# A quarter of the split products taken whole, the identity made on chip, and the loads issued by one engine

## The edit

Items 4 to 7: the last of the four chunks of the first product is one matmul of unrounded float32 operands; the other three are split as before, so the second rounding and remainder of each item cover one chunk in place of two, and those of x three in place of four. The identity is computed by GpSimd (iota) and VectorE (is_equal); a copy of it is still loaded, later and into another tile, for the folds that VectorE takes of it. All w1 and w2 chunks are issued by SP, in another order; the indices' loads move from SP to GpSimd, those of the coefficients and of p1 from GpSimd to SP. In each item's list on TensorE, chunks 0 and 1 of the second product come ahead of the triangle's product.

```diff
+    SPLIT = C - 1
+    ROUNDED = (slice(0, 2), slice(2, SPLIT))
...
+        row_col = x2s[:, :].bitcast(I32)
+        table = ss[:, :]
...
-            sp.dma_start(ident, consts[:, 0:P]).then_inc(ident_in, 16)
-            load_w(2, w2, w2_raw, (0, 2))
-            load_w(1, w1, w1_raw, (1,))
-            for k, src in enumerate((idx1, idx2, idx3)):
-                sp.dma_start(idx_sb[0:1, k * B:(k + 1) * B], src.rearrange("(a n) -> a n", a=1)).then_inc(idx_in, 16)
-            load_w(1, w1, w1_raw, (2, 3))
+            load_w(1, w1, w1_raw, (0,))
+            load_w(2, w2, w2_raw, range(C))
+            load_w(1, w1, w1_raw, range(1, C))
+            sp.dma_start(coeff_sb[:, :], coeff.partition_broadcast(P)).then_inc(coeff_in, 16)
+            sp.dma_start(p1_in[:, :], b1).then_inc(p1_arrived, 16)
             for h, part in enumerate(HALVES):
                 sp.dma_start(w0t[:, part, :], ...).then_inc(w0_in[h], 16)
             load_x(0)
+            sp.dma_start(table, consts[:, 0:P]).then_inc(table_in, 16)
...
             def e_rest(b, h):
-                part = HALVES[h]
+                part = ROUNDED[h]
...
-            nc.gpsimd.memset(s_const[:, :], 0.0).then_inc(zeroed, 1)
+            nc.gpsimd.iota(row_col, [[1, P]], base=0, channel_multiplier=-1).then_inc(row_col_done, 1)
+            for k, src in enumerate((idx1, idx2, idx3)):
+                pool.dma_start(idx_sb[0:1, k * B:(k + 1) * B], src.rearrange("(a n) -> a n", a=1)).then_inc(idx_in, 16)
...
-            pool.dma_start(p1_in[:, :], b1).then_inc(p1_arrived, 16)
-            pool.dma_start(coeff_sb[:, :], coeff.partition_broadcast(P)).then_inc(coeff_in, 16)
...
             def first(b):
-                for c in range(C):
+                for c in range(SPLIT):
                     if c % 2 == 0:
                         pe.wait_ge(e_hi, 2 * (b - WHOLE) + c // 2 + 1)
                     pe.matmul(ps_a[b % 2][:, :], xh[:, c, :], eh[:, c, :], start=(c == 0), stop=False)
                     pe.matmul(ps_a[b % 2][:, :], xl[:, c, :], eh[:, c, :], start=False, stop=False)
-                for c in range(C):
+                pe.wait_ge(e_built, 2 * b + 2)
+                pe.wait_ge(x_last, b - WHOLE + 1)
+                for c in range(SPLIT, C):
+                    pe.matmul(ps_a[b % 2][:, :], xt[b % 2][:, c, :], raw[SLOT[b]][:, c, :], start=False, stop=False)
+                for c in range(SPLIT):
                     if c % 2 == 0:
                         pe.wait_ge(e_lo, 2 * (b - WHOLE) + c // 2 + 1)
-                    last = pe.matmul(ps_a[b % 2][:, :], xh[:, c, :], el[:, c, :], start=False, stop=(c == C - 1))
+                    last = pe.matmul(ps_a[b % 2][:, :], xh[:, c, :], el[:, c, :], start=False, stop=(c == SPLIT - 1))
...
+                second(b - 2, slice(0, 2))
                 low_turn(b - 2)
-                second(b - 2)
+                second(b - 2, slice(2, C))
                 ranks(b - 2)
...
             def x_keep(b):
-                    act.activation(xs[b % 2][0][:, :, :], t[:, :, :], ACT.Copy).then_inc(tr_hi["x"], 1)
+                    act.activation(xs[b % 2][0][:, 0:SPLIT, :], t[:, 0:SPLIT, :], ACT.Copy).then_inc(tr_hi["x"], 1)
+                    act.activation(xt[b % 2][:, SPLIT:C, :], t[:, SPLIT:C, :], ACT.Copy).then_inc(x_last, 1)
             def e_round(b, h):
-                part = HALVES[h]
+                part = ROUNDED[h]
...
-            act.dma_start(w1_raw[:, 0, :], w1[0:P, :]).then_inc(w_in[1][0], 16)
-            for c in (1, 3):
-                act.dma_start(w2_raw[:, c, :], w2[c * P:(c + 1) * P, :]).then_inc(w_in[2][c], 16)
...
             def x_rest(b):
-                dve.tensor_tensor(xs[b % 2][1][:, :, :], t[:, :, :], xs[b % 2][0][:, :, :].bitcast(F32),
+                dve.wait_ge(x_last, b - WHOLE + 1)
+                dve.tensor_tensor(xs[b % 2][1][:, 0:SPLIT, :], t[:, 0:SPLIT, :], xs[b % 2][0][:, 0:SPLIT, :].bitcast(F32),
                                   ALU.subtract).then_inc(free, 1)
...
-            dve.wait_ge(ident_in, 16)
-            dve.tensor_reduce(m16[:, :], ident.rearrange(...), AX.X, ALU.add).then_inc(fold_done, 1)
-            dve.tensor_reduce(fold16[:, :], ident.rearrange(...), AX.X, ALU.add)\
-               .then_inc(fold_done, 1)
-            dve.tensor_tensor(fold64[:, :], ident[:, 0:RANK], ident[:, RANK:P], ALU.add).then_inc(fold_done, 1)
+            dve.memset(s_const[:, :], 0.0).then_inc(blank, 1)
+            dve.wait_ge(row_col_done, 1)
+            dve.tensor_scalar(ident, row_col, 0, None, ALU.is_equal).then_inc(ident_done, 1)
+            dve.wait_ge(ident_done, 1)
             diagonal(1, 0, first_diag)
...
             dve.tensor_scalar(coeff2[:, :], coeff_sb[:, :], 2.0, None, ALU.mult).then_inc(coeff_ready, 1)
+            dve.wait_ge(table_in, 16)
+            (the two reductions and the addition above, now of table)
```

More of the change, by code:

```diff
@@ L135, in lora_stack_kernel @@
         ps_s = ps("ps_s", [P, D])
-        ident_in = sem("ident_in")
+        table_in = sem("table_in")
         coeff_in = sem("coeff_in")
@@ L154, in lora_stack_kernel @@
         out_sent = [sem(f"out_sent{i}") for i in range(2)]
+        blank = sem("blank")
+        row_col_done = sem("row_col_done")
+        ident_done = sem("ident_done")
         zeroed = sem("zeroed")
@@ L171, in lora_stack_kernel @@
         tr_hi = {g: sem(f"{g}_tr_hi") for g in ("g1", "p1", "x", "y", "g12", "u2", "u3")}
+        x_last = sem("x_last")
         e_hi = sem("e_hi")
@@ L366, in _ @@
             nc.gpsimd.memset(xts[:, 0:P], 0.0).then_inc(zeroed, 1)
-            pool.dma_start(p1_in[:, :], b1).then_inc(p1_arrived, 16)
-            pool.dma_start(coeff_sb[:, :], coeff.partition_broadcast(P)).then_inc(coeff_in, 16)
-            pool.wait_ge(zeroed, 3)
+            pool.wait_ge(zeroed, 2)
             for t in p1t:
@@ L372, in _ @@
                     nc.gpsimd.tensor_copy(t[:, :, g, :], xts[:, 0:P].rearrange("p (c r) -> p c r", c=C)).then_inc(zeroed, 1)
-            pool.wait_ge(ident_in, 16)
+            pool.wait_ge(ident_done, 1)
             for c in range(1, C):
@@ L486, in q1_sum @@
                 wait_taken(("p1", 0))
-                pe.wait_ge(zeroed, 7)
+                pe.wait_ge(zeroed, 6)
                 thrice(ps_s[:, :], [lambda d, t=t: t[:, d, :, :].rearrange("p g r -> p (g r)") for t in p1t],
@@ L642, in ranks @@
                     .then_inc(o_ready, 1)
-            pe.wait_ge(zeroed, 1)
+            pe.wait_ge(blank, 1)
             keep_busy(7)
-            pe.wait_ge(ident_in, 16)
+            pe.wait_ge(ident_done, 1)
             g1_turn(0)
@@ L857, in _ @@
             act.activation(xts[:, P:2 * P + 2], ps_s[:, R1:XR], ACT.Copy).then_inc(xts_done, 1)
-            act.wait_ge(zeroed, 7)
+            act.wait_ge(zeroed, 6)
             act.activation(xts[:, 0:P].rearrange("p (g r) -> p g r", r=R1)[:, 0::2, :],
@@ L984, in low_rest @@
                                          lw[b % 2][lows, :].bitcast(F32), ALU.add, ALU.subtract).then_inc(l_done, 1)
-            dve.wait_ge(ident_in, 16)
-            dve.tensor_reduce(m16[:, :], ident.rearrange("p (b r) -> p b r", r=R2), AX.X, ALU.add).then_inc(fold_done, 1)
-            dve.tensor_reduce(fold16[:, :], ident.rearrange("p (b r) -> p r b", r=R2), AX.X, ALU.add)\
-               .then_inc(fold_done, 1)
-            dve.tensor_tensor(fold64[:, :], ident[:, 0:RANK], ident[:, RANK:P], ALU.add).then_inc(fold_done, 1)
+            dve.memset(s_const[:, :], 0.0).then_inc(blank, 1)
+            dve.wait_ge(row_col_done, 1)
+            dve.tensor_scalar(ident, row_col, 0, None, ALU.is_equal).then_inc(ident_done, 1)
+            dve.wait_ge(ident_done, 1)
             diagonal(1, 0, first_diag)
@@ L1004, in _ @@
             dve.tensor_scalar(coeff2[:, :], coeff_sb[:, :], 2.0, None, ALU.mult).then_inc(coeff_ready, 1)
+            dve.wait_ge(table_in, 16)
+            dve.tensor_reduce(m16[:, :], table.rearrange("p (b r) -> p b r", r=R2), AX.X, ALU.add).then_inc(fold_done, 1)
+            dve.tensor_reduce(fold16[:, :], table.rearrange("p (b r) -> p r b", r=R2), AX.X, ALU.add)\
+               .then_inc(fold_done, 1)
+            dve.tensor_tensor(fold64[:, :], table[:, 0:RANK], table[:, RANK:P], ALU.add).then_inc(fold_done, 1)
             dve.wait_ge(fold_done, 3)
-            dve.wait_ge(zeroed, 7)
+            dve.wait_ge(blank, 1)
+            dve.wait_ge(zeroed, 6)
             dve.tensor_copy(s_const[:, R1:R1 + R2], fold16[:, :]).then_inc(scatter_done, 1)
```

## The computation

```python
x = x + (x @ W0.T + b0 + (x @ (2*mask - 1)) * coeff)       # a mask of 512 x 512 for each item
x = x + (x @ W1.T + 0.5 * (x @ A1[idx1]) @ B1.T)           # rank 32, A chosen by index
x = x + (x @ W2.T + b2 + 2 * (x @ A2[idx2].T) @ B2[idx2])  # rank 16, both chosen by index
x = x + (x @ B3[idx3].T) @ A3[idx3].T                      # rank 16, both chosen by index
```

## Baseline

| what | value |
|---|---|
| median of 3 runs | 108.88 us (108.72 to 109.54) |
| profiled execution | 108.84 us, span 106.9 us |
| TensorE matmul busy | 98.9 us (93%) |
| VectorE busy | 70.9 us (66%) |
| ScalarE busy | 56.0 us (52%) |
| GpSimd busy | 47.4 us (44%) |
| granted TensorE clock | 1.00 |
| 62 to 85 us: TensorE / VectorE / GpSimd busy | 20.66 / 22.57 / 22.95 us of 23 |
| weight transfers: 5 issued by SP, 3 by ScalarE | 256 KB each, median 6.5 and 4.9 us to landing |

### Its profile

The page is one execution under the profiler, slowest core; times in us unless marked ns, Lnnn a source line. Parts: engine busy times, 40 slices in busy tenths (PEclk is TensorE's granted clock), DMA queues, the critical chain, the costliest instruction groups (busy, mean ns, idle before and its releaser), DMA issues.

```text
span 106.9 us, 1798 instructions
## 1 busy us (share of the span) xinstructions
PE 98.9 (93%) x507; PEld 78.0 (73%) x507; DVE 70.9 (66%) x108; ACT 56.0 (52%) x117; POOL 47.4 (44%) x43
## 2 busy tenths in 40 slices
PE   6679999999999999999999999699499999999990
PEld 6555887887488874948874887588388788888980
DVE  0369474692599678653799999999999933403231
ACT  1273842666654664541940985923964964322430
POOL 7303950000030003640070599999999995040220
PEclk9999999999999999999999999999999999999999
DMA  0999999767456999328999994020220212102022
GB/s 16 388 224 374 391 279 311 115 184 245 85 104 129 363 244 317 133 45 281 334 395 344 393 337 179 6 49 0 98 49 0 98 49 97 31 25 98 0 94 103
DMA packets 19726, 18.73 MB, mean 175 GB/s; under 512 B 11030, under 2 KB 11414, under 8 KB 19718
## 3 DMA queue, kind: packets, MB, share of 16 engines
q1 hardware_dynamic: 19062, 17.38, 52.0%
q0 software_dynamic: 224, 0.47, 2.3%
q10 hardware_dynamic: 432, 0.79, 2.1%
HBM read 16.53 MB, written 2.10 MB: 174 GB/s over the span
## 4 chain that ended last, share of the span: by engine, by line
PE 56%; DVE 26%; DMA 7%; issue 5%; ACT 2%; SPq 1%; POOL 0%; DVEq 0%; ACTq 0%; POOLq 0%
DVE m_raw L934 13%; PE ps_a L565 10%; PE ps_o L626 9%; PE ps_t L424 7%; DVE w_raw L934 7%; DMA w_raw<-in_L_cond_W_dram 7%; PE ps_o L469 5%; PE ps_l L482 5%; PE ps_s L482 4%; PE ps_o L475 3%; DVE xs_lo L909 2%; PE ps_l L594 2%; DVE lw L983 1%; PE ps_a L626 1%; DVE x L960 1%
## 5 line engine op out<-in xcount | busy, mean ns | idle before, releaser
L934 DVE SCALAR_TENSOR_TENSOR m_raw<-m_raw,coeff,w0t 128x1024 f32<-128x1024 int32 x12 | 22.7, 1910 | 2.5 <-issue 2.2
L360 POOL TENSOR_TENSOR g1t_lo<-v_whole,g1t_lo 64x512 fp32r<-64x512 f32 x8 | 13.9, 1739 | 17.8 <-ACT g1t_lo L781 17.8
L626 PE MATMUL ps_o<-g_hi,g1t_hi 128*128 128x512 f32 (+1 forms) x64 | 19.4, 386 | 0.0
L565 PE MATMUL ps_a<-m_raw,xt 128*128 128x512 f32 x32 | 14.4, 592 | 0.0
L626 PEld LDWEIGHTS ps_o<-g_hi,g1t_hi 128*128 128x128 f32 x64 | 11.3, 189 | 1.7
L626 PE MATMUL ps_o<-g_lo,g1t_hi 128*128 128x512 f32 (+1 forms) x32 | 12.1, 379 | 0.0
L915 DVE TENSOR_TENSOR g1t_hi<-ps_t,g1t_hi 128x512 fp32r<-128x512 f32 x8 | 5.5, 690 | 7.3 <-ACT g1t_hi L745 7.2
L565 PEld LDWEIGHTS ps_a<-m_raw,xt 128*128 128x128 f32 x32 | 5.8, 190 | 5.7 <-issue 5.4
L352 POOL TENSOR_TENSOR w2t_lo<-w_raw,w2t_hi 128x1024 fp32r<-128x1024 f32 x2 | 5.8, 2911 | 4.4 <-ACT w2t_hi L737 4.4
L934 DVE SCALAR_TENSOR_TENSOR w_raw<-w_raw,coeff,w0t 128x1024 f32<-128x1024 int32 x4 | 7.6, 1942 | 0.0
L960 DVE SCALAR_TENSOR_TENSOR x<-ps_a,xsum,b_sb 128x512 f32<-128x512 f32 x8 | 6.0, 745 | 2.2 <-PE ps_a L579 1.6
(11 more groups left out here) (178 smaller groups left out, 230.7 us busy)
## 6 DMA issues: line engine op xcount, KB each, us to landing
m_raw<-in_mask_Bx4096x_ik_dram SPq DMA_DIRECT2D x12, 512.0 KB, 5.7
x_in<-in_x_dram SPq DMA_DIRECT2D x4, 512.0 KB, 5.8
w_raw<-in_mask_Bx4096x_ik_dram SPq DMA_DIRECT2D x4, 512.0 KB, 6.7
out_dram<-out_sb SPq DMA_DIRECT2D x7, 256.0 KB, 2.0
w_raw<-in_L_cond_W_dram SPq DMA_DIRECT2D x5, 256.0 KB, 6.5
w0t<-in_L_cond_W_dram SPq DMA_DIRECT2D x2, 512.0 KB, 8.1
w_raw<-in_L_cond_W_dram ACTq DMA_DIRECT2D x3, 256.0 KB, 4.9
a_in<-in_L_cond_lora_A_dram SPq DMA_DIRECT2D x8, 64.0 KB, 2.5
```

The lines of the kernel that those rows point to most:

```text
L360: nc.gpsimd.tensor_tensor(v_lo[b % 2][0:RANK, :], v_whole[b % 2][0:RANK, :], v_hi[b % 2][0:RANK, :].bitcast(F32), ALU.subtract).then_inc(v ...
L565: last = pe.matmul(ps_a[b % 2][:, :], xt[b % 2][:, c, :], raw[SLOT[b]][:, c, :], start=(c == 0), stop=(c == C - 1))
L626: pe.matmul(t, xb[:, c, h, :], g12[g][:, c, cols], start=(c == 0 and h == 0 and g == 0), stop=False)
L934: dve.scalar_tensor_tensor(raw[SLOT[b]][:, part, :], raw[SLOT[b]][:, part, :].bitcast(I32), coeff2[:, b:b + 1], w0t[:, part, :], ALU.mult, ...
```

## Forecast, written ahead of the run

Bounds taken: weight waits until 10.2 us, TensorE to 50.7, mostly VectorE to 84.9, then TensorE. Start and middle gain 1.2 us each: 108.9 - 1.2 - 1.2 = 106.5 us, in 8 of 10 cases 105.2 to 108.2.

## On the chip

New time over old: 0.9725, so faster.

| | before | after |
|---|---|---|
| median | 108.98 us (108.72 to 109.54) | 106.22 us (105.90 to 106.73) |
| ratio | | 0.9725, 95% interval 0.9695 to 0.9755 |
| profiled execution, span | 108.84, 106.9 us | 106.20, 104.0 us |
| TensorE / VectorE / GpSimd busy from 62 to 85 us | 20.66 / 22.58 / 22.95 us | 23.00 / 18.67 / 20.65 us |
| granted TensorE clock | 1.00 | 1.00 |

A forecast was written before the change was run, and what follows sets the result against it.

The forecast's parts named there:

- the start: Until 10.2 us, TensorE waiting for weights: the second w1 chunk lands 2 to 3 us earlier, 1.2 us of that counted.
- the middle: From 50.7 to 84.9 us, mostly VectorE's: shorter builds and the later triangle's product, less extra TensorE work, net 1.2 us.
- the triangle's new place: Middle: half of the second products goes ahead of the triangle's product, for which TensorE stood 2.2 us.
- builds should shorten: Middle: a quarter fewer remainders in four items shortens mask builds, a pair taking 6.35 us beside remainders, 2.47 without.
- The price of the whole chunk: Middle, four items: float32 quarter costs 0.86 us against 0.68 for three rounded products, 0.7 us more for TensorE.
- The feared loss: First weights about 1 us later, VectorE still the middle's limit: 110 us; slower by over 1% given 0.06.

The follow-up runs named there:

- the start alone: Changed kernel with the unrounded quarter and the triangle's product's later place undone, against the kernel before: 108.14 us, ratio 0.9946 (0.9901 to 0.9990).

## Afterwards

### Why the prediction was right, and where it was not

The forecast was 106.5 us (105.2 to 108.2) against 106.22 measured. The direction and the main mechanism held, but the total came out this close by luck: two misses of size went opposite ways.

**Main cause: shorter GpSimd instructions stop stretching VectorE's builds.** In the kernel before, a mask build (L934) took 1.27 us alone and up to 4.12 us beside GpSimd's remainders, and VectorE set the pace from 50.7 to 84.9 us. In the kernel after the longest build takes 2.32 us, VectorE is ahead, and TensorE is busy for all 23.0 of the 23 us from 62 to 85 us (20.66 before). It is shown by the run in which GpSimd's second remainder alone was put back to its old length, with the other engines' work unchanged: pairs of builds of 5.2 to 6.6 us, the chain back on VectorE from 68.2 to 76.2 us, 107.33 us in place of 106.22. With the quarter undone on all engines it was 107.53 us, so by the medians GpSimd's length makes up 1.1 of the 1.3 us. With the start and the quarter, but the triangle's product in its old place, the kernel took 106.11 us, 2.0 us less than with the start alone (108.14 us): the quarter by itself brings nearly all of the middle's gain. With GpSimd's old length the kernel was still 0.8 us ahead of the start alone, with intervals that overlap; how much of that is due to the triangle's new place and how much to the shorter work of ScalarE and VectorE no run separates. The prediction had this mechanism right ("builds should shorten").

**The middle was mis-sized: 1.2 us forecast, 2.05 us measured.** The price of the whole chunk was about right: a first product of items 4 to 7 takes TensorE 3.09 to 3.12 us after the change and 2.90 us before, 0.85 us for all four, where 0.7 us were forecast. What failed is the size of the gain: with that price it was put at 1.9 us, and 2.05 + 0.85 = 2.9 us were found. The forecast gave the shorter builds no size of their own; the only wait that it named was TensorE's 2.2 us for the triangle's product, as the matmuls show it. In the trace of the kernel before, the weight loads for the same product show a third wait and more (us in total, times, longest us):

```profile
PEld ps_s L607 <- DVE z_sb L976: 3.1, 3, 1.6
PE ps_s L607 <- DVE z_sb L976: 2.2, 2, 1.4
```

The row of the weight loads, 3.1 us, comes closer to the 2.9 us that TensorE got back.

**The triangle's new place was credited with part of the gain, and brings none here.** With its place undone and the quarter kept the kernel took 106.11 us. When VectorE is ahead, the addition that the triangle's product waits for is done before TensorE comes to it. Without the quarter the new place may have helped, 108.14 to 107.53 us, but there too the intervals overlap.

**The start was mis-sized: 1.2 us forecast, 0.81 us in the trace, 0.67 us by the medians with the start alone (108.81 to 108.14 us).** The second w1 chunk was to land 2 to 3 us sooner; it landed 1.34 us sooner, at 8.15 us in place of 9.49. The forecast let the queue move 0.4 MB per us; in the kernel after it was 0.30 from 2 us to that landing. Then GpSimd's addition of its diagonal, which both times ran beside VectorE's remainders of w2, took 0.99 us in place of 0.49 and gave back 0.5 us: the transposes start 0.84 us sooner, at 9.34 in place of 10.18. The forecast had the ScalarE and VectorE work on w2 become the limit. In the trace of the changed kernel it did not, as the chain still runs through the second w1 chunk; it did in that of the kernel with the start alone, whose transposes start at 9.19 us. With the eight weight loads issued in their old order by two engines, and the rest of the change kept, the first w1 chunk landed at 4.3 us and most of this lead was gone in the trace (item 1's first product at 39.28 us; 38.60 after, 39.41 before). The time, 106.65 us with a ratio of 0.9758 (0.9701 to 0.9815) against 0.9725, cannot be told from that of the whole change, and five traces with the new loads differ among themselves by 0.69 us at this product, so what the order of the loads is worth stays open.

**The feared loss did not come.** The forecast's way to a slower kernel had VectorE wait for the later triangle's product, 0.7 us in each of three items, and stay the limit. VectorE does wait for that product's result now, up to 0.67 us ahead of each of two pairs of builds, but it is no longer the limit:

```profile
68.46 0.36 DVE L995 SCALAR_TENSOR_TENSOR lw<-ps_s,beta,lw 64x128 fp32r<-64x128 f32 x1 [0.66 <-ACT lw L808]
...
76.23 0.36 DVE L995 SCALAR_TENSOR_TENSOR lw<-ps_s,beta,lw 64x128 fp32r<-64x128 f32 x1 [0.67 <-ACT lw L808]
```

Both are rows of VectorE's timeline after the change; the bracket is the idle time before the instruction and what ended it.

### What to carry to other kernels

When VectorE and GpSimd are both nearly full in a stretch and their instructions wait for each other, the length of an instruction on one is part of the price of the other's: halving one GpSimd instruction per item was worth more here than the extra TensorE work it cost. Price a repair of a wait last: the same wait may vanish when the engine behind it gets faster, as the new place of the triangle's product shows. And read a wait of TensorE from its weight loads as well as from its matmuls.

### What the runs showed of the hardware

A build and a GpSimd remainder that meet do not share the time between them; one goes after the other. In the timeline of the kernel before, single instructions:

```profile
61.68 1.79 DVE L934 SCALAR_TENSOR_TENSOR w_raw<-w_raw,coeff,w0t 128x1024 f32<-128x1024 int32 x1
62.33 3.41 POOL L352 TENSOR_TENSOR w2t_lo<-w_raw,w2t_hi 128x1024 fp32r<-128x1024 f32 x1
63.39 3.42 DVE L934 SCALAR_TENSOR_TENSOR w_raw<-w_raw,coeff,w0t 128x1024 f32<-128x1024 int32 x1
...
67.91 2.38 POOL L352 TENSOR_TENSOR e_lo<-w_raw,e_hi 128x1024 fp32r<-128x1024 f32 x1
69.61 4.12 DVE L934 SCALAR_TENSOR_TENSOR m_raw<-m_raw,coeff,w0t 128x1024 f32<-128x1024 int32 x1
70.26 2.38 POOL L352 TENSOR_TENSOR e_lo<-w_raw,e_hi 128x1024 fp32r<-128x1024 f32 x1
```

GpSimd's instruction of 62.33 takes 3.41 us, as the build of 61.68 is ahead of it: it ends at 65.74, 2.27 us after that build. The build of 63.39 in turn ends at 66.81, 1.07 us after GpSimd's instruction. The build of 69.61 is passed by twice: one remainder ends at 70.29, the next, issued at 70.26, ends at 72.64 after its 2.38 us, the shortest time of any such remainder in this trace, and the build ends 1.09 us after that. The Trainium skill, page "SBUF — State Buffer", section "SBUF: two separate sides", says that a VectorE instruction with two SBUF inputs and a GpSimd instruction that reads SBUF contend for a shared port pair, which one holds for its whole instruction while the other blocks. This trace agrees: a build that takes 1.27 us alone ends 1.07 and 1.09 us after GpSimd's end in these two places.
